# Two small attentions: operands gathered inside SBUF instead of through HBM, and a route's loads issued earlier

## What was changed

The parts and the value rows are held in SBUF across both stages, and nothing of them goes to HBM. A unit's operands are put together by transfers from SBUF to SBUF, one for each of the six row blocks of each head and of each of q and k: 48 transfers of 16 KB where there were 8 of 96 KB. The route's three loads are issued directly after the projection's weights. The loop of SP over the units is written out for the small attentions.

```diff
-def route_top2(c, s, block, tag, softmax, copies, rows):
+def route_top2(c, s, tag, softmax, copies, rows):
...
-    @block.sync
-    def _(sp):
+    def load(sp):
         sp.dma_start(w[:, :], c.dram[f"{tag}_w"]).then_inc(loaded, 16)
         sp.dma_start(bias[:, :], c.dram[f"{tag}_b"].to_broadcast([P, E])).then_inc(loaded, 16)
         sp.dma_start(lower[:, :, :], c.dram["lower"].to_broadcast([P, E, E])).then_inc(loaded, 16)
-        sp.wait_ge(rows_ready, GROUPS)
...
+    def add(block):
+        @block.sync
+        def _(sp):
+            sp.wait_ge(rows_ready, GROUPS)
...
+    return load, add
...
 class Heads:
...
     def hold(self, s):
...
+        if self.small:
+            self.mixed = s.sb(f"{tag}_mixed", [P, TILES, HEADS, self.width])
+            lengths = {"q": SEQ, "k": self.keys}
+            self.part = {n: [s.sb(f"{tag}_{n}_part{i}", [P, BATCH, lengths[n]], BF16) for i in range(3)] for n in "qk"}
+            self.v_all = s.sb(f"{tag}_v", [P, HEADS, TILES, self.out_rows])
...
 def stage_project_small(c, h, route):
...
-            n = 0
-            for i, (name, parts, rows) in enumerate((("q", Q_PARTS, h.q), ("k", K_PARTS, h.k))):
-                for sem, p in ((hi_done, HI), (mid_done, MID), (lo_done, LO)):
-                    sp.wait_ge(sem, i + 1)
-                    for k in range(6):
-                        if parts[k] == p:
-                            for b in range(BATCH):
-                                dst = rows[:, k * h.width:(k + 1) * h.width, b, :]
-                                sp.dma_start(dst, part[name][p][:, b, :]).then_inc(stored, 16)
-                                n += 16
-            sp.wait_ge(v_copied, TILES)
-            sp.wait_ge(v_filled, 2)
-            sp.dma_start(h.v, v[:, :, :, :]).then_inc(stored, 16)
-            sp.wait_ge(stored, n + 16)
+            load_route(sp)
...
-        route(s, block)
+        add_route(block)
...
 def stage_attend(c, h, scale, w_qk=None, w_out=None):
...
             def load_qk(i, b):
                 for g in range(G):
-                    head = bass.ds(i * G + g, 1)
-                    sp.dma_start(q[b][0:h.rows, 0, :, g, :], h.q[head, :, b, :].rearrange("g r (x n) -> (g r) x n", x=2)).then_inc(qk_in[b][g], 16)
-                    sp.dma_start(k[b][0:h.rows, 0, g, 0:h.keys], h.k[head, :, b, :].rearrange("g r n -> (g r) n")).then_inc(qk_in[b][g], 16)
+                    head = slice((i * G + g) * W, (i * G + g + 1) * W)
+                    for n in range(6):
+                        here = slice(n * W, (n + 1) * W)
+                        sp.dma_start(q[b][here, 0, :, g, :], h.part["q"][Q_PARTS[n]][head, b, :].rearrange("r (x n) -> r x n", x=2)).then_inc(qk_in[b][g], 16)
+                        sp.dma_start(k[b][here, 0, g, 0:h.keys], h.part["k"][K_PARTS[n]][head, b, :]).then_inc(qk_in[b][g], 16)
...
             def load_v(i, b):
...
+                if h.small:
+                    sp.dma_start(v[b][:, :, :, :], h.v_all[:, i * G:(i + 1) * G, b * KT:(b + 1) * KT, :]).then_inc(v_in[b], 16)
...
-            with sp.Fori(0, last) as i:
-                for b in range(2):
-                    unit(i, b, False)
+            if h.small:
+                for i in range(last):
+                    for b in range(2):
+                        unit(i, b, False)
...
-        QK_LOADS, V_LOADS = 32, 16 * (1 + G * h.null if h.small else 2)
+        QK_LOADS, V_LOADS = 192, 16 * (1 + G * h.null if h.small else 2)
```

More of the change, by code:

```diff
@@ L645, in _ @@
         sp.dma_start(lower[:, :, :], c.dram["lower"].to_broadcast([P, E, E])).then_inc(loaded, 16)
-        sp.wait_ge(rows_ready, GROUPS)
[L647 to L679, removed]
-            dve.wait_ge(act_out, 1)
[L681 to L700, removed]
+    def add(block):
+        @block.sync
+        def _(sp):
+            sp.wait_ge(rows_ready, GROUPS)
+            parts = [(slice(g * GRP, (g + 1) * GRP), shares[32 * g:32 * g + E, :]) for g in range(GROUPS)]
+            store_rows(sp, c, rows, parts, E, copies, 2 * copies if copies == 1 else copies, stored)
+        @block.tensor
+        def _(pe):
+            pe.wait_ge(loaded, 48)
+            for t in range(TILES):
+                ins = nc.tensor.matmul(pl[:, t, :], c.xnT[:, t * P:(t + 1) * P], w[:, :], start=True, stop=True)
+            ins.then_inc(logits_ready, 1)
+            pe.wait_ge(share_ready, 1)
+            for t in range(TILES):
+                g, k = divmod(t, GRP // P)
+                ins = nc.tensor.matmul(pt[32 * g:32 * g + E, k * P:(k + 1) * P], share[:, t, :], c.ident[:, :], start=True, stop=True)
+                if k == GRP // P - 1:
+                    ins.then_inc(turned, 1)
+        @block.vector
+        def _(dve):
+            count = [0]
+            def link(ins):
+                count[0] += 1
+                ins.then_inc(step_done, 1)
+                dve.wait_ge(step_done, count[0])
+            dve.wait_ge(loaded, 48)
+            dve.wait_ge(logits_ready, 1)
+            link(nc.vector.tensor_tensor(logit[:, :, :], pl[:, :, :], bias[:, :].unsqueeze(1).to_broadcast([P, TILES, E]), ALU.add))
+            if softmax:
+                link(nc.vector.tensor_reduce(out=stat[:, 0, :], in_=logit[:, :, :], op=ALU.max, axis=AX.X))
+                nc.vector.tensor_tensor(share[:, :, :], logit[:, :, :], over_last(stat[:, 0, :], E), ALU.subtract).then_inc(act_in, 1)
+            else:
+                nc.vector.memset(stat[:, 0, :], 0.0).then_inc(act_in, 1)
+                dve.wait_ge(act_out, 1)
+            rank_below(nc, link, score[:, :, :], lower[:, :, :], (earlier[:, :, :, :], equal[:, :, :, :]), rank[:, :, :])
+            link(nc.vector.tensor_scalar(rank[:, :, :], rank[:, :, :], 1.5, None, ALU.is_lt))
+            dve.wait_ge(act_out, 1)
+            src = share if softmax else score
+            link(nc.vector.tensor_tensor(share[:, :, :], src[:, :, :], rank[:, :, :], ALU.mult))
+            link(nc.vector.tensor_reduce(out=stat[:, 1, :], in_=share[:, :, :], op=ALU.add, axis=AX.X))
+            link(nc.vector.reciprocal(stat[:, 2, :], stat[:, 1, :]))
+            nc.vector.tensor_tensor(share[:, :, :], share[:, :, :], over_last(stat[:, 2, :], E), ALU.mult).then_inc(share_ready, 1)
+            for g in range(GROUPS):
+                dve.wait_ge(turned, g + 1)
+                here = slice(32 * g, 32 * g + E)
+                nc.vector.tensor_copy(shares[here, :], pt[here, :]).then_inc(rows_ready, 1)
+        @block.scalar
+        def _(act):
+            act.wait_ge(act_in, 1)
+            if softmax:
+                nc.scalar.activation(share[:, :, :], share[:, :, :], ACT.Exp).then_inc(act_out, 1)
+            else:
+                nc.scalar.activation(score[:, :, :], logit[:, :, :], ACT.Sigmoid).then_inc(act_out, 1)
@@ L956, in __init__ @@
         self.keys = SEQ + null
-        self.part = BF16 if self.small else F32R
+        self.operand = BF16 if self.small else F32R
         self.rows = 6 * width if self.small else 3 * width
         self.moved = BF16 if self.small else F32
[L960 to L963, removed]
         if not self.small:
+            self.v = nc.dram_tensor(f"{tag}_v_rows", (P, HEADS, TILES, self.out_rows), F32, kind="Internal").ap()
             self.v_lo = nc.dram_tensor(f"{tag}_v_low_rows", (P, HEADS, TILES, self.out_rows), F32, kind="Internal").ap()
@@ L970, in hold @@
         tag, G, terms = self.tag, self.together, 1 if self.small else 2
-        self.q_sb = [s.sb(f"{tag}_q{i}", [P, terms, 2, G, GRP], self.part) for i in range(2)]
-        self.k_sb = [s.sb(f"{tag}_k{i}", [P, terms, G, SEQ + 32 * self.null], self.part) for i in range(2)]
+        self.q_sb = [s.sb(f"{tag}_q{i}", [P, terms, 2, G, GRP], self.operand) for i in range(2)]
+        self.k_sb = [s.sb(f"{tag}_k{i}", [P, terms, G, SEQ + 32 * self.null], self.operand) for i in range(2)]
         self.v_null_sb = [s.sb(f"{tag}_vn{i}", [P, G, self.out_rows]) for i in range(2)] if self.null else None
         self.zero = s.sb(f"{tag}_zero", [P, 1])
-        self.mixed = s.sb(f"{tag}_mixed", [P, TILES, HEADS, self.width]) if self.small else None
+        if self.small:
[3 more added lines that the diff above has]
+            self.v_all = s.sb(f"{tag}_v", [P, HEADS, TILES, self.out_rows])
         self.filled = s.sem(f"{tag}_filled")
@@ L1009, in stage_project_small @@
         rest = {n: s.sb(f"{tag}_{n}_rest", list(full[n].shape)) for n in "qk"}
-        part = {n: [s.sb(f"{tag}_{n}_part{i}", list(full[n].shape), BF16) for i in range(3)] for n in "qk"}
-        v = s.sb(f"{tag}_v", [P, HEADS, TILES, h.out_rows])
+        part, v = h.part, h.v_all
         pq = [s.ps(f"{tag}_pq{i}", [P, GRP]) for i in range(2)]
@@ L1019, in stage_project_small @@
         hi_done, rest_done, mid_done, lo_done = (s.sem(f"{tag}_{n}") for n in ("hi", "rest", "mid", "lo"))
-        stored = s.sem(f"{tag}_stored")
+        load_route, add_route = route(s)
         block = s.block()
@@ L1235, in stage_attend @@
```

(27 more changed lines are left out.)

## The program it belongs to

```python
def _L3_attn_ref(x, W_Q, W_K, W_V, W_o):
    Q, K, V = (heads(W_Q), heads(W_K), heads(W_V))      # 16 heads of 8
    scores = jnp.einsum('bhqd,bhkd->bhqk', Q, K) / D_HEAD ** 0.5
    scores = scores + causal
    probs = jax.nn.softmax(scores, axis=-1)
    out = jnp.einsum('bhqk,bhkd->bhqd', probs, V)
    return out.transpose(0, 2, 1, 3).reshape(B, S, D_MODEL) @ W_o

def _L3_ffn_ref(x, ...):
    probs = jax.nn.sigmoid(xt @ router_w.T + routing_bias)
    topk_p, topk_idx = jax.lax.top_k(probs, 2)          # 2 of 8 experts
    ...
```

## Baseline

| what | us |
|---|---|
| time, median of 3 runs (lowest to highest) | 2515.43 (2512.89 to 2517.22) |
| the profiled execution's own time | 2514.48 |
| its span | 2512.7 |
| mean granted TensorE clock | 0.902 of full speed |
| PE busy | 2003.6 (80%) |
| DVE busy | 1663.0 (66%) |
| ACT busy | 1205.3 (48%) |
| POOL busy | 850.7 (34%) |
| landing of a row of maxima, 4 KB form, median | 1.6 |

### Its profile

How to read it: one execution, slowest core, us unless ns; L and a number is a source line. 1 busy time by engine, 2 the same in 40 slices (tenths; PEclk the granted TensorE clock), 3 DMA queues, 4 the chain that set the end, 5 groups by cost and what they waited for, 6 DMA issues and landing times. The chain is left out here.

```text
span 2512.7 us, 39899 instructions
## 1 busy us (share of the span) xinstructions
PE 2003.6 (80%) x11265; PEld 1234.7 (49%) x11265; DVE 1663.0 (66%) x3073; ACT 1205.3 (48%) x2549; POOL 850.7 (34%) x701
## 2 busy tenths in 40 slices
PE   5699997559999999999823344999987359999898
PEld 3267776236666666666511222444435224443676
DVE  6879999435555555555488754676638357775798
ACT  1055554326666666666511120566664216666554
POOL 0357675126666666665600030000004300000475
PEclk9899999769999999999956765899998659999999
DMA  1066663530000000000000034011104421110564
GB/s 37 0 144 144 141 151 82 185 127 29 30 28 19 30 28 30 28 25 24 17 9 1 0 123 112 22 38 27 42 14 88 171 49 34 35 37 22 123 147 105
DMA packets 84323, 157.08 MB, mean 63 GB/s; under 512 B 11856, under 2 KB 49648, under 8 KB 76832
## 3 DMA queue, kind: packets, MB, share of 16 engines
q1 hardware_dynamic: 83536, 155.47, 24.3%
q10 hardware_dynamic: 720, 0.79, 0.1%
HBM read 116.04 MB, written 39.98 MB: 62 GB/s over the span
## 5 line engine op out<-in xcount | busy, mean ns | idle before, releaser
L1603 ACT ACTIVATE a_e_sb<-a_ps 128x512 f32<-128x512 f32 (+3 forms) x1168 | 532.5, 494 | 470.1 <-PE a_ps L1493 245.4
L1675 DVE TENSOR_REDUCE a_neg_max_sb<-a_pm 128x1 f32<-128x512 f32 (+3 forms) x1152 | 574.7, 550 | 125.8 <-PE a_pm L1454 70.4
L1409 POOL TENSOR_TENSOR a_e_lo_sb<-a_e_sb,a_e_hi_sb 128x512 fp32r<-128x512 f32 (+3 forms) x384 | 384.0, 1008 | 274.5 <-ACT a_e_hi_sb L1592 271.7
L1490 PE MATMUL a_ps<-a_q_sb,a_k_sb 97*128 97x512 bf16 (+11 forms) x1536 | 460.1, 346 | 6.1 <-ACT a_e_sb L1603 5.5
L1452 PE MATMUL a_pm<-a_k_sb,a_q_sb 96*128 96x512 bf16 (+7 forms) x1152 | 381.7, 365 | 34.6 <-DMA a_k_sb<-a_k_parts 21.9
L934 POOL TENSOR_TENSOR e_hidden_sb<-e_prod_sb,e_share_sb 128x512 f32<-128x512 f32 x224 | 336.5, 1522 | 159.4 <-DVE e_prod_sb L898 125.8
L1490 PEld LDWEIGHTS a_ps<-a_q_sb,a_k_sb 97*128 97x128 bf16 (+2 forms) x1536 | 204.6, 144 | 165.5 <-ACT a_e_sb L1603 110.7
L907 DVE TENSOR_TENSOR e_hid_lo_sb<-e_hidden_sb,e_hid_hi_sb 128x512 fp32r<-128x512 f32 x224 | 268.2, 1199 | 0.1
L926 POOL MEMSET e_hidden_sb<- 128x1 f32 x3 | 0.3, 102 | 774.1 <-POOLq L73 774.1
L860 ACT ACTIVATE e_silu_sb<-e_pg 128x512 f32<-128x512 f32 x224 | 134.1, 599 | 198.0 <-PE e_pu L790 197.9
L1452 PEld LDWEIGHTS a_pm<-a_k_sb,a_q_sb 96*128 96x128 bf16 (+1 forms) x1152 | 148.8, 132 | 122.6 <-DVE a_neg_max_sb L1675 62.8
(11 more groups left out here) (305 smaller groups left out, 3391.1 us busy)
## 6 DMA issues: line engine op xcount, KB each, us to landing
e_share_sb<-e_shares SPq DMA_DIRECT2D x112, 512.0 KB, 6.3
a_v_rows<-a_v_hi_sb SPq DMA_DIRECT2D x2, 4160.0 KB, 18.7
a_v_low_rows<-a_v_lo_sb SPq DMA_DIRECT2D x2, 4160.0 KB, 27.7
a_vv_sb<-a_v_rows SPq DMA_DIRECT2D x32, 260.0 KB, 2.7
a_vlo_sb<-a_v_low_rows SPq DMA_DIRECT2D x32, 260.0 KB, 2.9
a_v_rows<-a_v_sb SPq DMA_DIRECT2D x2, 4096.0 KB, 12.9
a_vv_sb<-a_v_rows SPq DMA_DIRECT2D x16, 512.0 KB
e_gu_sb<-in_e_w SPq DMA_DIRECT2D x56, 128.0 KB, 5.5
```

The lines of the kernel that those rows point to most:

```text
L1409: nc.gpsimd.tensor_tensor(e_lo[n % E_RING][:, lo:], e[n % E_RING][:, 0, lo:], e_hi[n % E_RING][:, lo:].bitcast(F32), ALU.subtract).then_in ...
L1490: ins = nc.tensor.matmul(bank[:, lo - first:], k[b][0:terms[m], m, g, t * P:(t + 1) * P], q[b][0:terms[m], m, half, g, lo - first:], start ...
L1603: nc.scalar.activation(e[st % E_RING][:, g, lo:], ps[n % RING][:, lo:], ACT.Exp, scale=scale).then_inc(exp_done, 1)
L1675: nc.vector.tensor_reduce(out=dst, in_=bank[:, 0:hi], op=ALU.max, axis=AX.X, negate=True).then_inc(trial_read, 1)
```

## Forecast, written ahead of the run

It took route waits on HBM stores and SP's queue of 48 loads per unit as setting the end: -45 + 76 + 18 + 15, or +64 us, giving 2580 us, range 2535 to 2660 us.

## Timing with the edit

The edit cost 15.4% of the run time.

| | before | after |
|---|---|---|
| time, median | 2516.32 us (2512.89 to 2521.43, 4 runs) | 2905.11 us (2903.89 to 2906.72, 4 runs) |
| span of the profiled execution | 2512.7 us | 2904.9 us |
| mean granted TensorE clock | 0.902 | 0.847 |
| projection and route, layer 2 (first load of its weights to first load of the attention) | 1458.1 to 1547.6, 89.5 us | 1457.8 to 1527.2, 69.4 us |
| the same, layer 3 | 1956.8 to 2033.3, 76.6 us | 2152.5 to 2203.9, 51.4 us |

The change makes the kernel slower: ratio 1.1544, 95% interval 1.1522 to 1.1565. The two stages of projection give back 20.1 and 25.1 us; the two attentions take 215.6 and 221.7 us more. The sum, 392.1 us, is the difference of the two spans (392.2 us).

What follows compares the result with a forecast made beforehand.

Steps and rivals of the forecast that it cites:

- The route's gain: In both small-attention projection stages, early route weights and no stores end PE's idle 21.6 and 23.2 us: about -45 us.
- What would be waited for: In both attentions, the row of maxima lands about 6.3 us late in six units each, +76 us; delayed starts, +18 us.
- The price of an issue: On SP's queue, each 16 KB operand transfer issues in 0.34 us, so a unit's 48 loads take 16 us.
- The forecast's dearer case: If SP's transfers issue at 0.47 us, like back-to-back 96 KB loads, the stalls double and the time nears 2670 us.
- late rows: Row of maxima queued behind 48 operand loads and value loads, about 6.3 us late in six units of each attention: +76 us.
- starts: At each attention's start, both buffers load ahead of the first row of maxima: some 9 us each, +18 us for both.
- slower matmuls after a stall: On PE after a dozen new stalls, four matmuls take 0.62 us instead of 0.40: 15 us more, an estimate.

## Looking back

### Why the prediction was right in its direction and wrong in its size

**The main cause.** A transfer with both ends in SBUF took 0.67 to 0.72 us to issue on SP's queue, where a transfer of the same 16 KB from HBM took 0.30 us and a store of 16 KB to HBM 0.295 us. A unit (four heads of one sequence) needs 48 such loads, which therefore held the queue for 36 us, where a whole unit used to last 36.8 us; the row of maxima (negated maxima of the scores, moved into the q operand) that half of the unit's scores wait for came 38.1 us after the first load instead of 8.3 us, and a unit took 65.4 us. With the same 48 pieces loaded from HBM the kernel took 2616.26 us against 2905.11 us; with the same bytes moved inside SBUF in 8 pieces, 2470.22 us. The row's place in the queue is not the whole cause: issued ahead of three quarters of the loads, it left the kernel at 2837.17 us. It takes both: many issues, and the price of each. The Trainium skill's page "Perfetto Trace Analysis" (Optimizing DMA Performance, What "DMA-bound" means) names the issuing engine's track, solid with DMA slices, as a limit of its own, which is not the moving of data. The trace agrees: the queue was solid for 36 us of a unit while the DMA engines were busy a tenth of it.

**The route's gain: right.** It was forecast that early loads of the route's weights and no stores to wait for would save about 45 us. The early loads alone, with all stores left in, made the kernel 45.6 us faster. The stores did not need to go: it was the route's place behind them in SP's queue that cost.

**What would be waited for: right, but one wait was left out.** It was forecast that SP's queue, with 48 issues where there were 8, would bring the row of maxima too late in six units of each attention, and that the start of each attention would be delayed by two buffers' loads. Both are in the trace: 17.76 us of waiting for that row in one unit, 215.1 us in the twelve, and a first score of layer 2 at 78.0 us after the first load (1528.11 to 1606.13) where it was 30.0 us (1548.44 to 1578.48). Left out was that the operands themselves would come late inside the units: PE waited 89.5 us for them there, 24 times. With 48 loads from HBM no such wait occurred, so this too came with the price of an issue.

**The price of an issue: the step that failed.** It was taken as 0.34 us, from sixteen stores of the same 16 KB and 8 rows that go from SBUF to HBM. That is the right size and the wrong pair of ends. The loads took 0.745 us each with the gap. By 0.405 us more for each of 48 loads in twelve units, and of 96 at each of two starts, the sum grows by 233 and 78 us, 311 us in all, to about 2890 us, an estimate; 2905.11 us was measured, and the two kernels with 48 loads, from SBUF and from HBM, differ by 289 us. The forecast's dearer case, 0.47 us and near 2670 us, came from loads out of HBM as well and lay beyond the upper end of its range, 2660 us, so the range held no price of this kind.

**The terms beside it.** Near the price that was assumed, with 48 loads from HBM at 0.30 us and 0.35 us with the gap, the splitting cost 146 us (2616.3 us against 2470.2 us with 8 loads from HBM, both with the route's early loads), where the forecast had 76, 18 and 15 us for late rows, starts and slower matmuls after a stall, 109 us. In that kernel PE waited 96.7 us for the late rows; the first score of layer 2 came 40.5 us after the first load instead of 29.7, 10.8 us later where 9 was forecast. The third term was too small as well: PE's busy time in two units of layer 2, 38.5 and 37.4 us at a granted clock of 0.89 and 0.93, is 3.0 and 2.0 us above the 35.5 us of the unit before the change, which had the full clock. In a unit of the changed kernel, at 0.79, it is 3.7 us, or some 44 us for twelve such units, an estimate.

**What could have been read before.** The kernel before had a transfer from SBUF to SBUF in the very queue: the row of maxima, which the prediction calls a store. It took 0.51 us to issue in these two attentions (4 KB), and 0.59 us as the median with the 2 KB rows of another one, beside value rows of 512 KB from HBM with 0.39 us. With 0.51 us in the same sum the forecast comes to about 2710 us, and with 0.59 us to about 2770 us (224 us for the late rows, 63 us for the starts), estimates from these rows: still short, but outside the range that was given.

### What to carry to other kernels

Price a planned transfer by a row whose two ends lie in the same memories, not by one of the same size. Before one large load is split into many on a single queue, compare the sum of their issues with the time of the unit that they must hide in, and look at which small transfer stands behind them. Keeping data in SBUF saved nothing here, since the loads from HBM were already hidden; issuing the route's loads ahead of a wait in the same queue gave all of the gain, 45.6 us with the HBM stores and loads left as they were.

### What the runs showed of the hardware

For the loads of these attentions, the time to issue a transfer on SP's queue hardly followed its size, and followed the memory that it came from. From SBUF to SBUF: 0.67 and 0.72 us for 16 KB, 0.60 and 0.62 us for 96 KB, 0.69 us for 512 KB, 0.51 us for a row of maxima of 4 KB. From HBM to SBUF: 0.30 us for 16 KB, 0.33 to 0.43 us for 96 KB, 0.39 us for 512 KB. The pair of memories alone does not fix the price: from SBUF to HBM it was 0.295 us for 16 KB, but 0.60 and 0.75 us for the 256 KB of a part. Why an operand load with both ends in SBUF costs about twice as much, the runs don't show, nor whether another engine's queue would ask the same price; that wasn't tried.

TensorE fell to its lower level in the two longer waits of a unit. Before them its granted clock was 1.00, and a matmul of 128 columns took 0.22 us. Behind a wait of 6.78 us the clock was 0.50, and such a matmul took 0.31 us. Behind the next wait, of 17.76 us, four matmuls took 0.62 us that take 0.40 us at the upper level; from 6.7 us later on the clock was 1.00 again. Over a unit with such waits the granted clock was 0.79, against 1.00 without, and PE's work took 39.2 us instead of 35.5 us.
